# Message passing and routed experts in one kernel: expert weights prepared first, expert tiles of the first six groups ahead of the rest

## The chip, the cores and the metric

One core of one Trainium2 chip runs one program. The metric is device microseconds of a whole execution; several executions are timed and their median is given. Engines: TensorE (PE; its weight loads are listed as PEld), VectorE (DVE), ScalarE (ACT), GpSimd (POOL) and SyncE (SP), each with its own instruction queue that runs strictly in order, and 16 DMA engines.

## The reference

64 graphs of 128 nodes, 128 features each: 8192 tokens. Two residual layers.

```
x = x + relu(LN(x) @ W_upd + mean_over_neighbours(adj, LN(x) @ W_msg) + bias)
t = LN(x)                                  # 8192 tokens x 128
p = softmax(t @ Wr + br); top 2 of 8 experts, weights p_a, p_b scaled to sum 1
h = gelu((LN(t) * ln_g[e] + ln_b[e]) @ W1[e] + b1[e])     # 128 -> 512
x = x + sum over the two experts of weight * (h @ W2[e] + b2[e])   # 512 -> 128
```

Each token has a lower and a higher expert index; the kernel calls them low and high.

## The kernel before, in words

**Stage A, the graph layer and the routing.** The 64 graphs are taken as 8 groups (STEPS) of 8 graphs; two groups make one of 4 batches. `stage_a(step)` (L240) writes every engine's queue by one loop over j from -4 to 11, in which each engine's own `step(j)` issues its share of the groups in flight. In step j TensorE turns group j+1 (`turn_normalized`, L674), makes its two projections (`products`, L685), turns the new rows of group j (`turn_rows`), makes the messages of group j+1 and the router's logits of group j. ScalarE copies results out of PSUM (L574, L538), normalizes (`normalize_again` L542, and L598 for the next group but one), and turns the adjacency into floats (L593). VectorE computes the new rows (`residual`, L1067), their statistics, the routing of a batch (`route`, L1131), each token's place in its expert's list (`places`, L1094), and the low halves of the normalized tokens (`low_of_tokens`, L1089). GpSimd takes a power for the softmax (L488) and scatters the rows of a group into the lists in DRAM, 8 indirect DMAs a group, 64 in all (`scatter`, L463). A batch's scatters wait for `places` of that batch, and `places` waits for the power.

**The expert weights.** W1 is loaded (L349), multiplied on TensorE by a matrix that holds the second layer's normalization gain and centring (`w1_products` L663, 8 experts, four at j = -1 and four at j = 0; the matrix is made by `w1_factors` L936 at j = -1), copied back by ScalarE (L606), its largest entry found (`largest_w1`, L958), and then W1 and W2 are split into a high and a low 16-bit half (L610, L612 on ScalarE; `low_halves` L1007 on VectorE at j = 6 to 9). `b2_rows` (L992) does the same for b2 on two partitions after stage A.

**The tile table.** After the last batch `tails` (L1181) and the code from L1248 compute on VectorE which 128-row tile of which list each slot reads: first all low lists, expert by expert, in 70 slots (SLOTS), then all high lists. TensorE turns four columns of it (L777); VectorE writes it as integers (L1294 to L1298, semaphore `tab_ready`). A high tile must come at least 16 slots (RING) after the low tiles whose rows it contains; if the order doesn't give that, a `gap` of empty slots is put in, and slots beyond 140 (USUAL) run in a branch of their own, `RARE`, pair by pair. SP and ScalarE write a block of padding rows behind each list's end (`pad_tails`, L322).

**Stage B, the experts.** Slots are taken two at a time (a pair; 69 pairs here). SP loads the two tiles' rows into a ring of 16 slots that reuses the row buffer SR (`load`, L368). TensorE turns them (`turn`, L788), VectorE copies them out (`keep`, L1315), TensorE runs the first product in three 16-bit parts (`up`, L812: 24 matmuls), ScalarE takes gelu and the high half (L624, L630), VectorE the low half (`low_half`), TensorE runs the second product two pairs later (`down`, L827), VectorE adds into the rows (`combine`, L1307), and GpSimd writes each tile back: low tiles into the high lists (`pass_on`, L492), high tiles to the output (`store`). A ring slot is loaded again only when its tile has been written back (L375). Before the first load SP waits for every scatter, for the padding and for the table:

```
for n in range(STEPS - SLOTS_SR, STEPS):
    landed(sp, n)
sp.wait_ge(padded[0], 16 * E)
sp.wait_ge(tab_ready, 7)
```

Of the kernel before, what the change touches and what calls it, by code (L numbers as in the profile page):

```python
# [11 lines left out]
P = 128  # L12
# [7 lines left out]
G = 8  # L20
# [26 lines left out]

LAG = 2
# [25 lines left out]
def moe_gnn(nc, x, adj, W_msg, W_upd, bias, Wr, br, ln_g, ln_b, W1, b1, W2, b2, out):  # L74
    ctx = ExitStack()
    with ctx:
# [6 lines left out]
        rows = nc.dram_tensor("rows", (PAD_SEG + P, ROW), F32, kind="Internal").ap()  # L83

# [6 lines left out]
        expert = sb("expert", [P, 2, E], F32)  # L91
# [24 lines left out]
        b2row = sb("b2row", [2, E, D], F32)  # L116
        b2s = sb("b2s", [E, D], F32)
        b2hi = sb("b2hi", [2, E, D], F16)
        b2t = sb("b2t", [P, E, D], F16)
        halfsel = sb("halfsel", [2, 1], F32)  # L120
        ones2 = sb("ones2", [P, P], F16)
        amax = sb("amax", [P, 3], F32)
        amax_all = sb("amax_all", [P, 3], F32)
# [32 lines left out]
        cnti = sb("cnti", [P, LISTS], I32)  # L156
        ntf = sb("ntf", [P, 2, E], F32)
        inc = sb("inc", [P, 2, 2, E], F32)
        tw = sb("tw", [P, 3, 2, E], F32)
# [8 lines left out]

# [6 lines left out]
        b2sc = XNT[0:2].rearrange("p h n -> p (h n)").rearrange("p (e n) -> p e n", e=E)  # L175
        b2hi32 = UH[0:2].rearrange("p g d -> p (g d)")[:, 0:E * D].rearrange("p (e n) -> p e n", e=E)


        R = SR[:].rearrange("p r g c -> p (r g) c")[:, 0:RING]
# [18 lines left out]
        w1_in, w2_in = sem("w1_in"), sem("w2_in")  # L198
# [24 lines left out]
        weights_ready = sem("weights_ready")  # L223
# [9 lines left out]
        N_GNN_W = 8  # L233
# [18 lines left out]
        UH_BANK = (2, 0, 1, 2)  # L252

# [77 lines left out]
        def _(sp):  # L331
# [17 lines left out]
            sp.dma_start(w1f[:], W1.rearrange("e d h -> d e h")).then_inc(w1_in, 16)  # L349
            for e in range(2):  # L350
                sp.dma_start(w2f[:, e * 4:(e + 1) * 4], W2[e * 4:(e + 1) * 4].rearrange("e (c p) d -> p e c d", p=P))\
                    .then_inc(w2_in, 16)
# [5 lines left out]

            sp.wait_ge(consts, N_CONSTS)
# [23 lines left out]

            for i in range(TURNS):
                load(*at(i))
            all_pairs(sp, load, load_high, TURNS)
# [20 lines left out]
        def _(pool):  # L407
# [19 lines left out]

            const(pool.memset(tri[:], 1.0))
# [10 lines left out]
            for k in range(2):  # L439
                const(pool.memset(last_of[k], 0.0))  # L440
# [4 lines left out]
            const(pool.affine_select(out=jmat[:], in_=ident[:], compare_op=ALU.not_equal, fill=-1.0, base=1 - P,  # L445
                                     pattern=[[0, P]], channel_multiplier=1))
            for k in range(2):
                const(pool.tensor_copy(last_of[k][:, :, P - 1], ident[0:E, k * HE:(k + 1) * HE]))
            const(pool.iota(rev[:], pattern=[[0, BG], [-1, E]], base=E, channel_multiplier=0,
                            allow_small_or_imprecise_dtypes=True))  # L450
            const(pool.iota(expert[:], pattern=[[0, 2], [1, E]], base=0, channel_multiplier=0,
                            allow_small_or_imprecise_dtypes=True))
            const(pool.iota(rowb[:], pattern=[[SEG, LISTS]], base=0, channel_multiplier=0,
                            allow_small_or_imprecise_dtypes=True))
            const(pool.iota(halfsel[:], pattern=[[0, 1]], base=0, channel_multiplier=1,
# [20 lines left out]

            def step(j):
                if group(j):
                    tokens_of(j)
                if j == 2:  # L480
                    pool.wait_ge(amax_in, 1)
# [36 lines left out]
        def _(act):  # L518
            act.dma_start(wgnn[:, 0:D], W_upd).then_inc(gnn_w, 16)
            act.dma_start(wgnn[:, D:], W_msg).then_inc(gnn_w, 16)  # L520
            act.dma_start(b2s[:], b2).then_inc(gnn_w, 16)
# [5 lines left out]
            act.dma_start(b2row[:], b2.rearrange("(o e) d -> o e d", o=1).partition_broadcast(2)).then_inc(gnn_w, 16)  # L527
            act.wait_ge(consts, N_EARLY)
            nc.scalar.activation(warm[:], euler[:, 0:1], ACT.Sqrt)
            act.dma_start(small_rows[0:E, :], ln_g).then_inc(ffn_w, 16)  # L530
            act.dma_start(small_rows[E:2 * E, :], ln_b).then_inc(ffn_w, 16)
            act.dma_start(b1row[:], b1).then_inc(ffn_w, 16)
# [35 lines left out]

            def step(j):
# [18 lines left out]
                if group(j + 2):  # L588
                    n = j + 2
                    act.wait_ge(adj_in[n % 2], 16 * (n // 2 + 1))  # L590
                    if n >= 2:
                        act.wait_ge(msg_done, 3 * (n - 1))
                    nc.scalar.activation(AF[:, n % 2], ADJ[:, n % 2], ACT.Copy).then_inc(adj_f32, 1)  # L593
# [7 lines left out]
                if j < 0 and has_roots(j):  # L601
                    roots(j)
# [789 lines left out]
```

## Time and profile before

| | us |
|---|---|
| median of 3 runs | 485.13 (480.61, 485.13, 487.26) |
| the profiled execution | 480.16, of which its span 478.3 |
| busy in the span: PE, DVE, ACT, POOL | 367.9, 299.2, 268.4, 219.4 |
| chain that ended last, by engine | PE 61%, ACT 11%, DVE 8%, POOL 8%, waiting to issue 8%, DMA 2% |

The page's second part, 40 slices of 12 us each, shows the two stages and what lies between them:

```
PE   1939999978987934010599999999999999999771
POOL 5000000021686447876045665556565665656534
```

The digits are tenths of a slice's time in which the engine was busy. Stage A is slices 0 to 16, stage B slices 19 to 39; in slices 14 to 18 TensorE does little and GpSimd works on.

### The profile page before, as it was taken

What the parts mean: (1) busy time and instruction counts of PE and PEld (TensorE: products, weight loads), DVE (VectorE), ACT (ScalarE), POOL (GpSimd) and SP (SyncE); (2) the same over time, 40 slices, a digit from 0 to 9 for tenths busy, and PEclk for the clock granted to TensorE, in tenths of its full rate; (3) what the DMA queues carried; (4) which work ended last, traced back from release to release, by engine and by line L of the source; (5) the groups of instructions that cost most, each with busy time, mean ns of one, the idle gap of its engine ahead of it and who ended that gap; (6) DMA issues with size and microseconds to landing.
All of it is one profiled execution on the core that took longest, in us unless ns stands there. A gap on an engine that the chain in (4) does not pass through costs nothing.

```text
span 478.3 us, 13299 instructions
## 1 busy us (share of the span) xinstructions
PE 367.9 (77%) x4398; PEld 309.8 (65%) x4399; DVE 299.2 (63%) x931; ACT 268.4 (56%) x377; POOL 219.4 (46%) x246
## 2 busy tenths in 40 slices
PE   1939999978987934010599999999999999999771
PEld 1512647666665723000598989989898989899771
DVE  5469071999995699850265675656666667666631
ACT  4231548669569747000276667666676767677630
POOL 5000000021686447876045665556565665656534
PEclk9975799779678855555599999999999999999987
DMA  8921030213222022622536455545454443444201
GB/s 263 382 72 44 2 88 0 87 46 110 83 81 102 13 80 80 237 102 102 147 106 183 136 177 159 165 155 164 145 146 114 122 127 107 132 120 126 75 24 30
DMA packets 50069, 55.42 MB, mean 116 GB/s; under 512 B 6579, under 2 KB 42837, under 8 KB 50032
## 3 DMA queue, kind: packets, MB, share of 16 engines
q1 hardware_dynamic: 39760, 32.33, 23.7%
q0 software_dynamic: 8608, 21.51, 12.5%
q10 hardware_dynamic: 1664, 1.13, 0.8%
q8 instruction: 18, 0.29, 0.3%
q14 instruction: 19, 0.16, 0.1%
HBM read 31.42 MB, written 24.60 MB: 117 GB/s over the span
## 4 chain that ended last, share of the span: by engine, by line
PE 61%; ACT 11%; issue 8%; DVE 8%; POOL 8%; DMA 2%; SPq 0%; POOLq 0%; DVEq 0%; ACTq 0%
PE zz L820 8%; PE zz L696 7%; POOL rows L468 7%; PE zz L822 6%; PE zz L821 6%; PE msg L838 6%; PE msg L836 6%; PE msg L837 6%; ACT XN L598 3%; ACT XT L547 3%; PE bank L794 2%; PE msg L833 2%; PE msg L794 1%; PE zz L682 1%; DVE st L1028 1%
## 5 line engine op out<-in xcount | busy, mean ns | idle before, releaser
L624 ACT ACTIVATE zz<-zz,sc 128x1024 f32<-128x1024 f32 x69 | 75.1, 1088 | 116.9 <-PE zz L822 116.9
L820 PE MATMUL zz<-XN,w1h 128*128 128x128 f16 x552 | 101.3, 223 | 8.6 <-DVE XN L1317 4.2
L822 PE MATMUL zz<-XN,w1l 128*128 128x128 f16 x552 | 100.9, 222 | 0.0
L821 PE MATMUL zz<-XN,w1h 128*128 128x128 f16 x552 | 100.8, 222 | 0.0
L836 PE MATMUL msg<-w2h,w1f 128*128 x552 | 100.7, 221 | 0.0
L837 PE MATMUL msg<-w2l,w1f 128*128 x552 | 100.7, 221 | 0.0
L838 PE MATMUL msg<-w2h,ADJ 128*128 x552 | 100.7, 221 | 0.0
L496 POOL DMA_INDIRECT rows<-SR x70 | 68.6, 979 | 64.9 <-DVE SR L1312 54.1
L1304 DVE SCALAR_TENSOR_TENSOR ADJ<-zz,sc,w1f 128x1024 f16<-128x1024 f32 x69 | 88.0, 1275 | 12.2 <-ACT w1f L630 12.2
L504 POOL DMA_INDIRECT out_rows<-SR x68 | 66.5, 977 | 49.5 <-DVE SR L1312 37.7
L1312 DVE SCALAR_TENSOR_TENSOR SR<-msg,SR 128x128 f32<-128x128 f32 x138 | 41.9, 346 | 73.1 <-PE msg L838 72.0
L468 POOL DMA_INDIRECT rows<-SR,pos x64 | 65.0, 1016 | 38.3 <-DVE pos L1129 20.0
L630 ACT ACTIVATE w1f<-zz,sc 128x1024 f16<-128x1024 f32 x69 | 76.8, 1114 | 3.9
L820 PEld LDWEIGHTS zz<-XN,w1h 128*128 x552 | 54.7, 99 | 16.4 <-issue 8.9
L821 PEld LDWEIGHTS zz<-XN,w1h 128*128 x552 | 54.9, 99 | 0.0
L822 PEld LDWEIGHTS zz<-XN,w1l 128*128 x552 | 54.8, 99 | 0.0
L838 PEld LDWEIGHTS msg<-w2h,ADJ 128*128 128x128 f16 x552 | 54.4, 99 | 0.0
L837 PEld LDWEIGHTS msg<-w2l,w1f 128*128 128x128 f16 x552 | 54.4, 99 | 0.0
L836 PEld LDWEIGHTS msg<-w2h,w1f 128*128 128x128 f16 x552 | 54.3, 98 | 0.0
L696 PE MATMUL zz<-wgnn,XNT 128*128 128x256 f32 x128 | 50.6, 534 | 2.6 <-ACT XNT L574 1.4
L696 PEld LDWEIGHTS zz<-wgnn,XNT 128*128 128x128 f32 x128 | 30.4, 263 | 11.6 <-issue 4.0
L482 POOL PARTITION_ALL_REDUCE amax_all<-amax x1 | 0.4, 386 | 80.4 <-DVE amax L960 80.4
(208 smaller groups left out, 607.8 us busy)
## 6 DMA issues: line engine op xcount, KB each, us to landing
SR<-rows SPq DMA_DIRECT2D x138, 132.0 KB, 2.4
X<-in_x SPq DMA_DIRECT2D x8, 512.0 KB, 3.8
ADJ<-in_adj SPq DMA_DIRECT2D x8, 512.0 KB, 3.5
w1f<-in_L_ffn_W SPq DMA_DIRECT2D x1, 2048.0 KB, 10.4
rows<-SR POOLq DMA_INDIRECT x70, 2.8
out_rows<-SR POOLq DMA_INDIRECT x68, 2.5
rows<-padrow SPq DMA_DIRECT2D x8, 132.0 KB, 2.6
rows<-SR,pos POOLq DMA_INDIRECT x64, 2.4
```

The costliest lines, as they stand in the source:

```text
L468: pool.indirect_dma_start(rows[:, :], bass.IndirectOffsetOnAxis(ap=pos[:, b % 2, k:k + 1], axis=0), SR[:, n % SLOTS_SR, g, :], None).then_ ...
L496: pool.indirect_dma_start(rows[:, :], bass.IndirectOffsetOnAxis(ap=R[:, q, POSB:POSB + 1].bitcast(I32), axis=0), R[:, q, :], None, bounds_ ...
L624: nc.scalar.activation(zz[u % 2][:], zz[u % 2][:], ACT.Gelu, scale=sc[:, 2:3]).then_inc(g_ready, 1)
L630: nc.scalar.activation(hh[:, u % DEEP], zz[u % 2][:], ACT.Copy, scale=sc[:, 5:6]).then_inc(hh_ready, 1)
L696: mm(to[:, g * 2 * D:(g + 1) * 2 * D], XNT[:, k // 2, col:col + P], wgnn[:], start=(g == 0), stop=False)
L820: mm(z, wh, xt[:, u % DEEP, 2 * k], start=True, stop=False)
L821: mm(z, wh, xt[:, u % DEEP, 2 * k + 1], start=False, stop=False)
L822: last = mm(z, w1l[c][:, bass.ds(ex[k], 1), :], xt[:, u % DEEP, 2 * k], start=False, stop=True)
L836: mm(y, hh[:, u % DEEP, at_c], w2h[c][:, bass.ds(ex[k], 1), :], start=False, stop=False)
L837: mm(y, hh[:, u % DEEP, at_c], w2l[c][:, bass.ds(ex[k], 1), :], start=False, stop=False)
L838: last = mm(y, hl[:, u % DEEP, at_c], w2h[c][:, bass.ds(ex[k], 1), :], start=False, stop=(c == C - 1))
L1304: stt(hl[:, u % DEEP], zz[u % 2][:], sc[:, 5:6], hh[:, u % DEEP], ALU.mult, ALU.subtract)\
```

## The change

Five edits, all in the order of work; what is computed is the same.

1. **w1 first.** W1 is loaded in four pieces right behind the first x, each with its own semaphore. The small weights for the factor matrix go first on ScalarE's queue and first in GpSimd's constants. `w1_factors` moves from j = -1 to j = -3; the products are made for experts 0 and 1 at j = -2, 2 to 4 at j = -1, 5 to 7 at j = 0. The search for the largest entries is cut in pieces by expert and spread over j = -2 to 1.
2. **Three lists of tiles.** The table has, for every expert: the whole tiles that the first six groups (FIRST = 6) fill alone, then the rest of the low list, then the high list. SP's first loads wait only for the table and for the scatters of the first six groups; 16 slots are loaded, then come all 14 padding writes (ScalarE writes none now), then the wait for the last 16 scatters, then the other loads. The ring moves to row buffers 2 and 3.
3. **The order around the end of stage A.** `places(2)` comes ahead of the last group's statistics; `low_of_tokens(5)` behind it. The table is computed by VectorE as soon as the totals are there, ahead of `places(3)`, with the four w2 low halves in between. The last power moves on GpSimd from behind group 4's scatters to behind group 5's. TensorE's `turn(1)` waits for `places(3)`, `down(0)` for w2 and b2.
4. **Splitting the weights.** w1's halves at j = 3 to 6 (ScalarE) and 4 to 7 (VectorE); w2's high halves at j = 7 and 8. ScalarE's adjacency copy moves from behind the tokens' high halves to right behind the XNT copies.
5. **b2.** Four small VectorE operations on eight partitions at j = 4; SP writes the two halves to DRAM and reads them back as two rows.

```diff
@@ sync
-            for n in range(2):
-                load_x(n)
-                load_adj(n)
+            load_x(0)
+            for k in range(HE):
+                sp.dma_start(w1f[:, 2 * k:2 * k + 2], W1[2 * k:2 * k + 2].rearrange("e d h -> d e h"))\
+                    .then_inc(w1_in[k], 16)
+            load_adj(0)
+            load_x(1)
+            load_adj(1)
...
+            sp.wait_ge(b2_ready, 2)
+            for k in range(2):
+                sp.dma_start(b2parts[k], b2half[:, k]).then_inc(b2_out, 16)
+            sp.wait_ge(b2_out, 32)
+            sp.dma_start(b2t[0:2], b2parts[:, :, :]).then_inc(b2_in, 16)
...
-            sp.wait_ge(fill_ready, 1)
-            pad_tails(sp, 0, E - 1, padded[0])
-            for n in range(STEPS - SLOTS_SR, STEPS):
+            for n in range(FIRST):
                 landed(sp, n)
-            sp.wait_ge(padded[0], 16 * E)
             sp.wait_ge(tab_ready, 7)
...
             for i in range(TURNS):
                 load(*at(i))
+            sp.wait_ge(fill_ready, 1)
+            pad_tails(sp, 0, E - 1, padded[0])
+            pad_tails(sp, E + 1, LISTS, padded[1])
+            for n in range(FIRST, STEPS):
+                landed(sp, n)
+            sp.wait_ge(padded[0], 16 * E)
@@ gpsimd
             def scatter(n):
                 b = n // PAIR
                 pool.wait_ge(pos_ready, b + 1)
+                pool.wait_ge(xlow_ready, n + 1)
...
-                if b is not None:
-                    pool.wait_ge(gap_ready, b + 1)
-                    pool.tensor_tensor(rt[:, 7], euler[:], rt[:, 6], ALU.pow).then_inc(ex_ready, 1)
+                if b is not None and b < BATCHES - 1:
+                    power(b)
+
+                if j == STEPS + 1:
+                    power(BATCHES - 1)
@@ scalar
+                if group(m) and group(j + 2):
+                    adjacency(j + 2)
...
+                if j == -2:
+                    adjacency(0)
+                    keep_w1(FIRST_EXPERTS[0])
...
-                if 5 <= j < 5 + C:
-                    c = j - 5
+                if 3 <= j < 3 + C:
+                    c = j - 3
...
+                if STEPS - 1 <= j <= STEPS:
+                    for c in range((j - STEPS + 1) * 2, (j - STEPS + 2) * 2):
+                        nc.scalar.activation(w2h[c][:], w2f[:, :, c], ACT.Copy, scale=sc[:, 4:5])\
+                            .then_inc(w2_high, 1)
...
-            act.wait_ge(fill_ready, 1)
-            pad_tails(act, E + 1, LISTS, padded[1])
@@ tensor
-                if -1 <= j <= 0:
-                    w1_products(range((j + 1) * 4, (j + 2) * 4))
+                if -2 <= j <= 0:
+                    w1_products(FIRST_EXPERTS[j + 2])
...
+                if isinstance(i, int) and i == 1:
+
+                    pe.wait_ge(pos_ready, BATCHES)
@@ vector, step(j)
+                if j == -3:
+                    w1_factors()
...
                 if group(j):
                     residual(j)
+                if end:
+                    places(batch(j, 3), Nothing())
+                    low_of_tokens(j - 2)
...
                 if b == BATCHES - 1:
-                    tails()
-                if b is not None:
+                    table()
+                    for c in range(C):
+                        w2_low(c)
+                if b is not None and not end:
                     places(b, stats1)
...
+                if 4 <= j < 4 + C:
+                    w1_low(j - 4)
+                if j == 4:
+                    b2_rows()
-                if group(j - 1):
+                if group(j - 1) and j != STEPS - 2:
                     low_of_tokens(j - 1)
```

`table()` holds what stood in `tails` and from L1248 on, for three lists in place of two, with some seven more small operations.

## Rows read from the trace of the kernel before

**Rows 1.** Windows: stretch, length; busy PE, PEld, DVE, ACT, POOL; clock; DMA share, GB/s.
```profile
25.00:33.00 8.00, 0.28 (x3) 0.09 (x1) 4.71 (x29) 3.05 (x9) 0.00 (x0) 0.79 0.23 69
33.00:41.00 8.00, 7.99 (x8) 2.00 (x8) 6.84 (x34) 0.60 (x1) 0.00 (x0) 0.50 0.22 66
...
190.00:230.00 40.00, 3.49 (x38) 2.31 (x36) 17.93 (x59) 2.18 (x3) 28.12 (x26) 0.50 0.41 142
```
**Rows 2.** Chain that ended last, 185 to 260: start, length, what.
```profile
190.89 3.13 POOL rt L488
...
224.39 2.43 DMA rows<-SR,pos
...
232.02 0.59 PE bank L794 x4
```
**Rows 3.** One line, L468: shortest, median, longest in ns; then issue to landing.
```profile
L468 POOL DMA_INDIRECT rows<-SR,pos x64: 956/960/1737, 117.2 to 224.4; - x64
...
DMA to landing us min/median/max: 2.4/2.4/4.4
```
**Rows 4.** Timeline of TensorE, 0 to 98: start, length, line, what.
```profile
10.46 0.25 PE L656 MATMUL bank<-ident,small_rows 16*128 16x16 f32 x1 [10.46 <-DMA b1row<-in_L_ffn_b]
...
33.01 2.08 PE L671 MATMUL bank<-w1f,w1h 128*128 128x512 f32 x2 [7.72 <-DVE w1h L947]
...
59.88 1.02 PE L671 MATMUL bank<-w1f,w1h 128*128 128x512 f32 x2
...
70.88 1.95 PE L682 MATMUL zz<-ident,XN 128*128 128x128 f32 x8
```
**Rows 5.** Timeline of VectorE, 0 to 98.
```profile
31.30 0.18 DVE L941 COPY small_cols<-bank 128x24 f32<-128x24 f32 x1
...
83.07 4.41 DVE L960 TENSOR_REDUCE amax<-w1f 128x1 f32<-128x4096 f32 x1
```
**Rows 6.** Timeline of ScalarE, 150 to 240.
```profile
149.17 1.05 ACT L593 ACTIVATE AF<-ADJ 128x1024 f32<-128x1024 int32 x1
...
170.75 3.19 ACT L547 ACTIVATE XT<-SR,nm,r 128x128 f32<-128x128 f32 x8 [2.60 <-DVE nm L1062]
...
177.67 1.06 ACT L567 ACTIVATE XTT<-zz 128x512 f32<-128x512 f32 x2
```
**Rows 7.** Timeline of TensorE, 150 to 240.
```profile
178.31 3.59 PE L730 MATMUL zz<-small_cols,XTT 128*128 128x8 f32 x16 [2.24 <-ACT XTT L567]
```
**Rows 8.** Timeline of VectorE, 150 to 240.
```profile
166.11 1.22 DVE L1092 TENSOR_TENSOR SR<-XT,SR 128x1016 f16<-128x1016 f32 x1 [3.18 <-ACT SR L586]
...
169.65 0.24 DVE L1045 RECIPROCAL inv<-root 128x16 f32<-128x16 f32 x1
...
174.93 1.64 DVE L1028 BATCH_NORM_STATS2 st<-SR 128x6 f32<-128x128 f32 x8
...
184.23 0.28 DVE L1134 TENSOR_TENSOR L<-zz,r 128x128 f32<-128x128 f32 x1
...
191.14 1.28 DVE L1011 SCALAR_TENSOR_TENSOR w2l<-w2f,sc,w2h 128x1024 f16<-128x1024 f32 x1
192.34 0.17 DVE L1183 COPY cntf<-zz 128x16 f32<-128x16 f32 x1
...
198.74 0.23 DVE L1248 TENSOR_SCALAR cnti<-cnti 128x16 int32<-128x16 int32 x1
...
206.39 0.13 DVE L1298 TENSOR_SCALAR tiles_used<-inc 1x1 int32<-1x1 f32 x1
```
**Rows 9.** Timeline of GpSimd, 170 to 260.
```profile
173.53 0.96 POOL L468 DMA_INDIRECT rows<-SR,pos  x1 [0.30 <-issue]
```
**Rows 10.** One line, L794, 254 to 259: shortest, median, longest, first and last start.
```profile
L794 PE MATMUL msg<-ident,SR x4: 219/220/220, 254.7 to 254.8; 128*128 128x128 f16 x4
```
**Rows 11.** Page: costliest groups (busy, mean ns; idle before); DMA issues (us to landing).
```profile
L496 POOL DMA_INDIRECT rows<-SR x70 | 68.6, 979 | 64.9 <-DVE SR L1312 54.1
...
rows<-SR POOLq DMA_INDIRECT x70, 2.8
```

More of the change, by code:

```diff
@@ new lines, in table @@
+                done.wait(m)
+                m = done(nc.vector.tensor_copy(inc[:, 0], ntf[:]))
+                done.wait(m)
+                a, s = 0, 1
+                while s < E:
+                    done(tt(inc[:, 1 - a, :, s:], inc[:, a, :, s:], inc[:, a, :, :E - s], ALU.add))
+                    m = done(nc.vector.tensor_copy(inc[:, 1 - a, :, :s], inc[:, a, :, :s]))
+                    done.wait(m)
+                    a, s = 1 - a, 2 * s
+                last = inc[:, a]
+                m = done(tt(tw[:, 0], last, ntf[:], ALU.subtract))
@@ new lines, in table @@
+                done.wait(m)
+                m = done(tt(tw[:, 2], expert[:], tw[:, 1], ALU.mult))
+                done.wait(max(mt, mb))
+                mt = done(tt(tw[:, 0], tw[:, 0], base3[:], ALU.add))
+                done.wait(mt)
+                mt = done(stt(tw[:, 0], tw[:, 0], float(PAD_SEG), tw[:, 1], ALU.subtract, ALU.mult))
+                done.wait(mt)
+                low, high = slice(0, 2), slice(2, 3)
+                for f, (of, part) in enumerate(((2, low), (2, high), (0, low), (0, high))):
+                    m = done(nc.vector.tensor_reduce(fld[:, f:f + 1], tw[:, of, part].rearrange("p r e -> p (r e)"),
+                                                     AX.X, ALU.add))
@@ new lines, in table @@
+                done.wait(m)
+                ts(fld[:, 2:4], fld[:, 2:4], float(PAD_SEG), None, ALU.add).then_inc(fld_ready, 1)
+                m = done(nc.vector.memset(experts[:], 0))
+                done.wait(m)
+                v.wait_ge(fld_row, 4)
+                for r, first, slots in ((0, 0, SLOTS), (1, SLOTS, TILES - SLOTS)):
+                    a, b = first // 2, (first + slots) // 2
+                    of = bank[5][0:1, r * P:r * P + slots].rearrange("o (t k) -> o t k", k=2)
+                    nc.vector.tensor_copy(tile_row[:, a:b], bank[5][0:1, (2 + r) * P:(2 + r) * P + slots]
+                                          .rearrange("o (t k) -> o t k", k=2)).then_inc(tab_ready, 1)
+                    nc.vector.tensor_copy(experts[:, a:b, 0:2], of).then_inc(tab_ready, 1)
+                    nc.vector.tensor_copy(experts[:, LAG + a:LAG + b, 2:4], of).then_inc(tab_ready, 1)
@@ L1188, in _ @@
+                ts(tiles_used[:], last[0:1, 2, E - 1:E], float(SLOTS), None, ALU.add).then_inc(tab_ready, 1)
             class Nothing:
@@ L1251, in _ @@
-            done.wait(m)
-            m = done(nc.vector.tensor_copy(inc[:, 0], ntf[:]))
-            done.wait(m)
-            a, s = 0, 1
-            while s < E:
-                done(tt(inc[:, 1 - a, :, s:], inc[:, a, :, s:], inc[:, a, :, :E - s], ALU.add))
-                m = done(nc.vector.tensor_copy(inc[:, 1 - a, :, :s], inc[:, a, :, :s]))
-                done.wait(m)
-                a, s = 1 - a, 2 * s
-            last = inc[:, a]
-            m = done(tt(tw[:, 0], last, ntf[:], ALU.subtract))
@@ L1271, in _ @@
-            done.wait(m)
-            done(ts(tw[:, 1], tw[:, 0], tcol[:, 0:1], None, ALU.is_le))
-            m = done(ts(tw[:, 2], last, tcol[:, 0:1], None, ALU.is_gt))
-            done.wait(m)
-            m = done(tt(tw[:, 1], tw[:, 1], tw[:, 2], ALU.mult))
-            mt = done(ts(tw[:, 0], tw[:, 0], tcol[:, 0:1], -float(P), ALU.subtract, ALU.mult))
-            done.wait(m)
-            m = done(tt(tw[:, 2], expert[:], tw[:, 1], ALU.mult))
-            done.wait(mt)
-            mt = done(tt(tw[:, 0], tw[:, 0], two(rowb[:]), ALU.add))
@@ L1298, in _ @@
-            ts(tiles_used[:], last[0:1, 1, E - 1:E], float(SLOTS), None, ALU.add).then_inc(tab_ready, 1)
-            b2_rows()
-            v.wait_ge(tab_ready, 7)
             def low_half(i, u):
```

256 lines of the change are left out of this document (136 added, 120 removed).

## The prediction

> **What bounds the kernel now.** I read the slices first, to see where TensorE, 77% busy over the span, is not: at the start, and for 40 us between the two stages. The windows give sizes: 3.49 us of work in the 40 from 190 to 230, and 0.28 in the 8 from 25 to 33 [rows 1]. The chain of waits says what runs in the hole: GpSimd's power at 190.89, then 24 scatters back to back, the last landing at 226.8, then row loads, and TensorE at 232.02 [rows 2]. VectorE had the tile table at 206.5 [rows 8], so for 18 us only scatters stood between table and experts. From then on pairs go at TensorE's pace: seven from 232.02 to 254.7, 3.24 each [rows 2, 10].
>
> At the head, the factor matrix waits until 31.30, by its place in VectorE's order [rows 5]; its inputs had landed by 10.46 [rows 4]. Then four experts' products fill TensorE from 33.01 on, eight instructions in 7.99 us and four to an expert, so 4.0 each, to 49.0, at a granted clock of 0.50; the other four, after 59.88, run at twice that rate [rows 1, 4].
>
> **Part 1: w1 first.** The products need the small weights, TensorE's small products (0.6) and VectorE's copy and factors (1.6, from 31.30 to just before 33.01). The small loads share the 16 DMA engines with the big ones; the last landed at 10.46 [rows 4] and there are still ten, so I keep that time: start at 12.4. Two experts at the lower rate, as at 33.01, which also follows an idle stretch, 8.0: 20.4. Then what ran from 11.1, behind the small products at 10.46, to 25.3 (turn, products and messages of group 0; the end is the 0.28 us in the window at 25): 14.2 with its waits, so 34.6. Three experts: before, those that followed products and messages ran at 1.02 for two instructions [rows 4], 2.1 an expert: 40.9. The work of step 0 from 49.0 to 59.88, 10.9: 51.8; the rest took 11.0 to the next turn at 70.88 with four experts and takes 8.9 with three: step 1 begins at 60.7, 10.2 earlier. The search over w1 stood on the chain in step 1 as one instruction of 4.41 [rows 5]; three experts of eight are 1.65 now, 2.7 saved. The other pieces and w2's lie where VectorE waits in steps -2 to 0. Sum 13. Bounds: if experts 2 to 4 run at the lower rate, 5.7 less, 7; if VectorE's pieces then push group 0's rows back by one more of 1.65, 5.5; if those 14.2 lose their waits and part of the lower rate, 16.
>
> **Part 2: ScalarE's adjacency copy.** 0.95 between the tokens' high halves and the normalizing of the next group but one [rows 6]; moved to where ScalarE waits for TensorE. It helps where that chain sets the step, twice I think, 1.9; elsewhere VectorE is full.
>
> **Part 3: the end of stage A**, in times of before. VectorE waited 3.18 for ScalarE until 166.11, then 3.5 of low halves stood ahead of 169.65 [rows 8]. Now only one w1 half (1.2) does: 5.5 earlier, with part 2 7.4: 162.3. Roots and residual 5.3 (169.65 to 174.93): 167.6. `places(2)`: the power ended at 194.0, and by 198.74 both places and two weight halves of 1.2 were done [rows 2, 8], so 2.3: 169.9. The low halves 1.2, then ScalarE's eight normalizations 3.2 (VectorE's statistics run beside them): 174.3. The logits' copies began at 177.67, TensorE's logits ended at 181.9 [rows 6, 7]: 4.2 later, so routing starts at 178.6 in place of 184.23, 5.6 earlier. Routing to table: from 184.23 to 192.34 another 8.1 as an upper bound (two weight halves lie in it): 186.7. The table was 0.4 in `tails` plus 7.8 from 198.74 to 206.5; seven more small operations at 0.13, as the last one: 9.1 [rows 8]. `tab_ready` at 195.8.
>
> GpSimd: group 3's scatters ended at 174.5 [rows 9], 172.6 now. Each costs 0.96 and 0.30 of issue, over the 24 of the chain 1.3 [rows 2, 3]. Sixteen: 193.7; the power, which is moved past eight of them, 3.1: 196.8. That is no loss: VectorE is behind it, with the table and four w2 halves of 1.2, until 200.6. `places(3)`: 202.9. What queues behind it is the first `keep`; what else waits for it is `turn(1)`, so the first pair starts at 203.1 against 232.02, 29 earlier. The loads for it (table 195.8, 5 us to turn, as from 226.8 to 232.02) are in time.
>
> But the last 16 scatters then run until 223.9, in GpSimd's queue ahead of every write-back. Eight pairs fit in the ring. `turn(8)` is wanted 22.7 after the first pair, at 225.8; its slot's second tile is written back from 225.2, 2.8 to land [rows 11], 3 to load: 231. The 14 paddings on SP end before that. TensorE stalls some 5 us; what is late next is nothing, as GpSimd's two write-backs of 0.98 plus 0.30 a pair are below 3.24. So `turn(8)` stands at 231 against 254.7: 23.7 gained. After the stall the clock may be low again; I take 2. Net 22. Bounds: 13, if the scatters slow (longest 1.74 [rows 3], against 0.96, for most of the 16); 27 without the stall.
>
> **Part 4.** w1 halves and b2's four operations add 2 to VectorE at j = 4, which has little slack: I take 1.4. b2's trip through DRAM (three transfers of 2.4 to 4.4 by [rows 3]) ends 60 us before its use. The b2 work removed, the 5 us behind 206.5, lay under scatters: nothing. The number of pairs stays 69: I counted on the reference's inputs 67 low tiles, 45 of them in the first list, and 67 high.
>
> **Sum.** 13 + 22 - 1.4 = 34 off the profiled execution's 480.2: 446. That execution was 5 us under the median shown, so I say 448.
>
> **A rule against it.** VectorE's work on experts now runs beside 16 scatters. Write-backs ran beside that same work at 0.979 on average [rows 11], scatters alone at 0.96: no slowing, and the sum stays 448. The page SBUF — State Buffer of the Trainium skill (section SBUF: two separate sides) says GpSimd cannot write descriptors while a VectorE copy, cast or scalar operation in a two-port mode holds their shared port; by that rule each scatter could wait for such an operation, which is rival 1.
>
> **Rivals.**
> 1. *Scatters and experts get in each other's way* (the rule just named, or DMA traffic). Each of 16 waiting up to one VectorE operation of 1.28 [rows 8] adds up to 20 to GpSimd's end and to `turn(8)`: 455 to 468. Against it, the 0.979; for it, the single 1.74. 0.14.
> 2. *The head gives nothing.* Group 0 is put behind 8 us of products and the lower clock holds through experts 2 to 4; the steps behind are then set by VectorE. Head 3 in place of 13: 458. For it, 0.50 through all of 33 to 41 [rows 1]. 0.13.
> 3. *The change doesn't do what it says*: the first pair waits for the last power and `places(3)`, and if GpSimd's first 16 scatters end 10 later than I have, the last 16 do too, and the handover gives 12: 458; if the pairs in fact begin only behind them, about 5: 465. 0.07.
> 4. *Slower.* The rest of the low lists now starts after 45 slots, nearer to the high tiles that need it. I count the largest start of a rest list less that of its high list as 51; 51 + 16 - 70 = -3, so no gap. From a gap of 4 slots on, the branch `RARE` runs its eight pairs alone: at least 3.24 each, 26, with nothing overlapped about twice that, 52: 500. The inputs speak against it. 0.03.
>
> **How the numbers follow.** My forecast has 0.63, 437 to 457. Range 435 to 465: below, both upper bounds, 16 + 27; above, rivals 1 to 3, and the lower bounds of both terms at once (5.5 + 13). About 2% is what a measurement can tell from no change, that is 10 us. Faster: my case, rivals 1 and 2 and most of 3, 0.92; within 2%, 0.05; slower, rival 4, 0.03.
>
> **What would show it.** First `w1_products` near 12; step 1's turn near 60; table done before `places(3)`; first pair some 43 before 232; 16 scatters at 1.3 beside pairs 0 to 7; one stall of some 5 us at the ninth pair; 69 pairs. It is wrong if the first pair starts only behind the last scatter, or if step 1 begins at 68 or later.

## The result, and the profile after

The changed kernel takes 447.28 us (median of 4; 442.67 to 448.63) against 483.82 for the kernel before: a ratio of 0.9223, 95% interval [0.9142, 0.9304]. The prediction was 448. The profiled execution is the quickest of the four: 442.67 us, span 440.8, against 480.16 and 478.3.

First the end of stage A and the start of stage B. Windows of the changed kernel (stretch, length; busy PE, PEld, DVE, ACT, POOL; clock; DMA share, GB/s):

```profile
168.00:188.00 20.00, 3.58 (x39) 2.15 (x35) 13.99 (x60) 1.18 (x2) 14.89 (x10) 0.50 0.39 117
188.00:198.00 10.00, 8.81 (x114) 8.43 (x112) 3.75 (x5) 5.89 (x6) 7.64 (x8) 0.76 0.82 254
...
208.00:218.00 10.00, 5.22 (x68) 5.00 (x67) 3.72 (x6) 2.21 (x3) 7.66 (x8) 0.76 0.54 167
```

The hole of TensorE, 40 us in [rows 1], is 20 us long, and behind it is a new, small one (5.22 us of work in the ten from 208). The chain that ended last, of the same stretch (start, length, what), answers to [rows 2, 10]:

```profile
178.14 7.12 POOL rt L505
...
187.65 0.61 PE bank L839 x4
...
206.94 3.69 DMA rows<-SR,pos
...
212.50 2.36 DMA SR<-rows
...
215.15 0.59 PE msg L839 x4
```

The experts now wait for the last power and `places(3)`, not for scatters: `turn(1)` stands at 187.65, 44.4 earlier than the 232.02 of [rows 2]. The small hole is the ninth pair's: the last scatter lands 3.69 us after 206.94, SP loads only then, and `turn(8)` stands at 215.15, 39.5 earlier than in [rows 10]. At the end 37.5 is left.

TensorE's head (start, length, line, what; compare [rows 4]):

```profile
14.18 2.08 PE L712 MATMUL bank<-w1f,w1h 128*128 128x512 f32 x2 [1.82 <-DVE w1h L995]
...
31.70 1.02 PE L712 MATMUL bank<-w1f,w1h 128*128 128x512 f32 x2
...
47.07 1.02 PE L712 MATMUL zz<-w1f,w1h 128*128 128x512 f32 x2
...
55.85 1.66 PE L723 MATMUL zz<-ident,XN 128*128 128x128 f32 x8
```

Only the first two experts run at the lower rate (2.08 for two instructions, though the record of the granted clock says 1.00 from 14 to 20 as well); step 1's turn is 15.0 earlier. VectorE's end of stage A, answering to [rows 8]:

```profile
131.40 0.25 DVE L1094 RECIPROCAL inv<-root 128x16 f32<-128x16 f32 x1
144.98 0.25 DVE L1094 RECIPROCAL inv<-root 128x16 f32<-128x16 f32 x1
...
177.53 0.13 DVE L1300 TENSOR_SCALAR tiles_used<-inc 1x1 int32<-1x1 f32 x1
177.59 4.85 DVE L1060 SCALAR_TENSOR_TENSOR w2l<-w2f,sc,w2h 128x1024 f16<-128x1024 f32 x4
...
185.28 0.23 DVE L1145 TENSOR_SCALAR rt<-rt,sc 128x16 f32<-128x16 f32 x1 [2.84 <-POOL rt L505]
...
187.31 0.28 DVE L1178 TENSOR_REDUCE pos<-rk 128x16 int32<-128x128 f32 x1
```

The last line but one is what I had not foreseen: VectorE waits 2.84 us for a power on GpSimd that began at 178.14 and took 7.1. One line's instructions each (shortest, median, longest in ns), the power, the scatters and the write-backs, beside [rows 3, 11]:

```profile
L505 POOL TENSOR_TENSOR rt<-euler,rt x4: 3038/3044/7107, 82.9 to 178.1; 128x16 f32<-128x16 f32 x4
...
L494 POOL DMA_INDIRECT rows<-SR,pos x64: 956/960/2898, 101.0 to 206.9; - x64
...
L528 POOL DMA_INDIRECT rows<-SR x70: 977/979/997, 208.2 to 319.9; - x70
```

The other three powers took 3.04; the scatters' median is unchanged, and 69 pairs are run.

### The profile page after: what moved, and what is told of

It is laid out like the page before. It is cut to its first block, busy times and chain, and to the rows that moved or that the text cites. A ratio compares the mean times of both kernels' runs of the same rounds, so it can differ in the third digit from the quotient of the medians.

```text
span 440.8 us, 13335 instructions
## 1 busy us (share of the span) xinstructions
PE 356.9 (81%) x4399; PEld 305.1 (69%) x4400; DVE 296.9 (67%) x944; ACT 267.1 (61%) x377; POOL 226.3 (51%) x247
## 4 chain that ended last, share of the span: by engine, by line
PE 57%; DVE 13%; POOL 11%; issue 8%; DMA 5%; ACT 3%; ACTq 1%; POOLq 0%; SPq 0%; DVEq 0%
PE zz L865 8%; POOL rows L494 8%; PE zz L867 7%; PE zz L866 7%; PE msg L886 6%; PE msg L885 6%; PE msg L884 6%; PE zz L737 3%; POOL rt L505 2%; DVE UH L1131 2%; PE bank L839 2%; DMA X<-in_x 2%; PE msg L881 2%; PE msg L839 2%; DMA b2s<-in_L_ffn_b 2%
## 5 line engine op out<-in xcount | busy, mean ns | idle before, releaser
L865 PE MATMUL zz<-XN,w1h 128*128 128x128 f16 x552 | 102.3, 224 | 9.1 <-DVE XN L1390 4.6
L866 PE MATMUL zz<-XN,w1h 128*128 128x128 f16 x552 | 101.9, 223 | 0.0
L528 POOL DMA_INDIRECT rows<-SR x70 | 68.6, 980 | 44.4 <-DVE SR L1385 32.4
L494 POOL DMA_INDIRECT rows<-SR,pos x64 | 67.7, 1057 | 37.4 <-DVE pos L1178 19.1
L737 PE MATMUL zz<-wgnn,XNT 128*128 128x256 f32 x128 | 43.2, 468 | 1.5 <-ACT XNT L616 1.5
L737 PEld LDWEIGHTS zz<-wgnn,XNT 128*128 128x128 f32 x128 | 26.1, 227 | 9.1 <-ACT XNT L616 2.6
```

The costliest lines, as they stand in the source:

```text
L737: mm(to[:, g * 2 * D:(g + 1) * 2 * D], XNT[:, k // 2, col:col + P], wgnn[:], start=(g == 0), stop=False)
L865: mm(z, wh, xt[:, u % DEEP, 2 * k], start=True, stop=False)
L866: mm(z, wh, xt[:, u % DEEP, 2 * k + 1], start=False, stop=False)
```

## The experiments

Times of whole executions differ by some us from run to run, so the traces were read by three marks as well: step 1's turn on TensorE, the inverse roots of step 6 on VectorE (150.47 before, 131.40 after), and the end of the span; "rest" is the end less the roots. From a0 on, each row is the changed kernel or an edit of it; e2 and e3 alone alter anything ahead of the roots.

| | median us | ratio to before [95%] | step 1's turn | roots 6 | rest |
|---|---|---|---|---|---|
| before | 482.8 to 483.8 | | 70.88 | 150.47 | 327.8 |
| changed | 447.28 | 0.9223 [0.9142, 0.9304] | 55.85 | 131.40 | 309.4 |
| a0_again | 445.75 | 0.9196 [0.9154, 0.9238] | 58.91 | 134.78 | 309.6 |
| e1_wait_all | 465.63 | 0.9592 [0.9509, 0.9676] | 60.73 | 136.54 | 329.8 |
| e2_head_back | 461.14 | 0.9539 [0.9468, 0.9611] | 71.41 | 147.47 | 308.3 |
| e3_adj_back | 450.24 | 0.9323 [0.9245, 0.9402] | 60.65 | 136.92 | 309.5 |
| e4_w2_late | 441.94 | 0.914 [0.9066, 0.9214] | 58.27 | 134.03 | 304.8 |
| e5_reduce | 445.6 | 0.9226 [0.9177, 0.9274] | 58.19 | 134.71 | 309.8 |
| e6_power_early | 451.49 | 0.9351 [0.9302, 0.94] | 60.41 | 135.47 | 314.5 |
| e8_inter | 439.77 | 0.912 [0.9077, 0.9163] | 55.51 | 130.92 | 304.0 |
| e9_late_inter | 441.34 | 0.9133 [0.9093, 0.9173] | 60.59 | 135.88 | 303.1 |
| e10_lead | 444.17 | 0.9199 [0.9163, 0.9236] | 58.12 | 133.75 | 308.1 |
| e11_late_six | 439.6 | 0.9097 [0.9058, 0.9135] | 56.21 | 131.85 | 300.2 |
| e12_lead_six | 442.96 | 0.9144 [0.9096, 0.9192] | 61.26 | 136.97 | 304.6 |

**a0_again**, the changed kernel unaltered.

> The changed kernel once more, unaltered, beside the three others on the same chip. In the traces so far the stretch from the inverse roots of step 6 to the end was 309.4 and 309.5 us in the changed kernel and in e3_adj_back, while these roots stood anywhere from 130.92 to 136.92 with the same head, and step 1's turn from 55.51 to 60.73. Theory (the head's length goes with the granted clock in its first 60 us, the rest is fixed): 309.5 again, step 1's turn between 55 and 61; median 447 plus or minus 2. Rival: the stretch behind step 6 varies as well, by over 1 us.

Rest 309.6 against 309.4: these two agree to 0.2. The head can't: over the eleven traces whose instructions ahead of the roots are the same (all rows but before, e2 and e3), step 1's turn lies from 55.51 to 61.26, mean 58.55. The four above 60 (e1, e6, e9 and e12) are those in which the granted clock fell to between 0.80 and 0.86 in the stretch from 30 to 40, from 40 to 50 or in both; in the other seven it was 1.00 in both.

**e1_wait_all: SP's early loads taken back.**

```diff
-            for n in range(FIRST):
+            sp.wait_ge(fill_ready, 1)
+            pad_tails(sp, 0, E - 1, padded[0])
+            pad_tails(sp, E + 1, LISTS, padded[1])
+            for n in range(STEPS - SLOTS_SR, STEPS):
                 landed(sp, n)
+            sp.wait_ge(padded[0], 16 * E)
             sp.wait_ge(tab_ready, 7)
...
```

> The changed kernel, in which SyncE, as before, writes the paddings and waits for all 64 scatters ahead of its first row load; the three lists, the order of the table and the head stay. Theory (the early loads are what part 3 gives): the first turn stands 5.2 us behind the last scatter's landing (before: 226.8 to 232.02; in the changed kernel the last scatter lands at 210.6), at 215.8 in place of 187.65, and the ninth pair's turn at 238.5 in place of 215.15, 23.4 later; with no stall there and so no second start at a low clock, some 2 us come back: 21 us slower than the changed kernel, 464 us. Rival (the earlier table and places, and the head, give it all; the loads would be hidden anyway): under 5 us, 447 or less.

The chain of e1:

```profile
212.15 2.44 DMA rows<-SR,pos
...
217.55 2.16 DMA SR<-rows
...
219.85 0.59 PE bank L837 x4
```

As in [rows 2], the experts begin 5.3 us behind the last landing (214.59 to 219.85). The rest grows by 20.4 (21 was expected), to 2.0 more than that of the kernel before. So part 3 lives on the loads that don't wait for the last 16 scatters; with these loads held back, the earlier table and places buy nothing.

**e2_head_back.**

```diff
-        FIRST_EXPERTS = (range(0, 2), range(2, 5), range(5, 8))
+        FIRST_EXPERTS = (range(0, 0), range(0, 4), range(4, 8))
@@ sync: w1's loads behind x 0 and 1 and their adjacency
@@ vector
-                if j == -3:
-                    w1_factors()
...
                 if j == -1:
+                    w1_factors()
...
```

> The changed kernel with the head as before: w1's load behind the first x and adjacency, the factor matrix at j = -1, products of four experts at j = -1 and four at j = 0; the search for the largest entries stays cut in pieces. Theory: step 1's turn goes from 55.85 back to near 70, and the inverse roots of step 5 (118.90 in the changed kernel) to near 133; everything behind moves by the same, 13 to 15 us: 456 to 459. Rival (the prediction's 10.2 for the products, the rest from elsewhere, because VectorE sets the later steps): 7 to 11 us, 450 to 454. Rival (the head gives nothing, stage A is set by VectorE's work from step 1 on): under 3 us.

TensorE of e2:

```profile
33.53 2.07 PE L711 MATMUL bank<-w1f,w1h 128*128 128x512 f32 x2 [6.84 <-DVE w1h L994]
...
71.41 1.95 PE L722 MATMUL zz<-ident,XN 128*128 128x128 f32 x8
```

The head of [rows 4] is back, and the roots of step 6 go to 147.47, 16.1 behind those of the changed kernel's trace and 13.3 behind the mean of the eleven (134.2); the medians differ by 13.9. The theory's 13 to 15 us hold, though not its 456 to 459 (the median is 461.14). Since e2 leaves the search for the largest entries in pieces, this prices the products' place alone.

**e3_adj_back.**

```diff
-                if group(m) and group(j + 2):
-                    adjacency(j + 2)
...
+                    if n >= 1:
+                        adjacency(n)
```

> The changed kernel with ScalarE's adjacency copy back behind the tokens' high halves, ahead of the next normalizing. Theory (the copy stood on the chain in two steps, 0.95 each): 2 us slower. What the trace of the changed kernel suggests (step 6 gained 4.3 us more than step 5): up to 5 us slower, with the loss appearing between the inverse roots of step 5 and those of step 6. Rival (VectorE sets those steps): no difference, and the times of the inverse roots stay within 0.5 us.

From step 2's roots to step 6's e3 takes 61.02 us (75.90 to 136.92), the changed kernel 61.30 (70.10 to 131.40), and the rests are 309.5 and 309.4: nothing from step 2's roots on, as the rival said, and nothing between steps 5 and 6 either (12.48 and 12.50). Yet whole executions are longer than those of the unaltered kernel, by 3.0 us in the medians, and by 4.5 beside a0, whose interval (up to 0.9238) lies below e3's (from 0.9245). In the trace that lies ahead of step 2's roots, where e3 moves the first copies too. TensorE of e3, and one of its windows:

```profile
35.64 2.08 PE L712 MATMUL bank<-w1f,w1h 128*128 128x512 f32 x2
...
60.65 1.95 PE L723 MATMUL zz<-ident,XN 128*128 128x128 f32 x8
```

```profile
30.00:40.00 10.00, 10.00 (x29) 3.91 (x28) 5.38 (x24) 5.74 (x14) 0.00 (x0) 0.77 0.18 52
```

The fifth expert ran at the lower rate (2.08; 1.12 in the changed kernel), at a granted clock of 0.77 where that showed 1.00. e1, e9 and e12, which don't touch the adjacency, have step 1's turn as late. So one trace doesn't tell whether the edit makes the head late or chance did; that is open.

**e4_w2_late.**

```diff
                 if b == BATCHES - 1:
                     table()
-                    for c in range(C):
-                        w2_low(c)
...
             keep(0, 0)
+            for c in range(2):
+                w2_low(c)
...
                 pair_low(*at(i))
+                if i == 0:
+                    for c in range(2, C):
+                        w2_low(c)
```

> The changed kernel, with VectorE's four low halves of w2 (1.2 us each) moved from behind the table to behind the last places: two behind the first keep, two behind the second. In the changed kernel the last power on GpSimd took 7.11 us (178.14 to 185.25) while VectorE ran these four; the other powers took 3.04. Theory (these four hold GpSimd up): the power takes 3.0 to 3.2, places are done some 4 us earlier, the first turn stands near 183.6, and the 16 scatters end 4 us earlier; the ninth pair is set by them, so the whole is 4 us shorter. Rival (the power is long by its place, whatever VectorE does): 7.1 again, and no gain.

GpSimd's power and the second turn in e4:

```profile
180.81 2.94 POOL L505 TENSOR_TENSOR rt<-euler,rt 128x16 f32<-128x16 f32 x1
```

```profile
187.65 0.59 PE L839 MATMUL bank<-ident,SR 128*128 128x128 f16 x4 [0.90 <-DMA SR<-rows]
```

The power is short, the second turn 2.6 earlier counted from the roots (53.6 in place of 56.2); not 4, as the row loads are now the last to come. At the ninth pair the chain now goes through GpSimd's write-back (from 208.77, landed 2.78 later) and no longer through the last scatter. The rest is 4.6 shorter.

**e5_reduce.** Does any VectorE work hold the power up?

```diff
@@ vector, beside e4's edit
-                        w2_low(c)
+                        done(nc.vector.tensor_reduce(st1[:, c, 0:1], w2f[:, 2 * c:2 * c + 2]
+                                                     .rearrange("p e c d -> p (e c d)"), AX.X, ALU.max))
```

> As e4_w2_late (the four low halves of w2 behind the first two keeps), but where they stood VectorE runs four reductions of 1024 elements from one operand in SBUF, about as long (1.2 us each by the 0.675 of 512 elements), whose results nobody reads. So VectorE is as busy beside the last power as in the changed kernel, but with one input. Theory (what holds the power up is VectorE's operation with both inputs in SBUF): power 2.9 to 3.1 us, the first VectorE instruction of the last places waits for VectorE's own work, not for GpSimd; places end 2.5 to 3 us earlier than in the changed kernel, counted from the inverse roots of step 6. Rival (any VectorE work on SBUF holds it up): power about 7.1 and VectorE waiting 2.8 for it, as before.

VectorE, then GpSimd in e5:

```profile
181.24 4.58 DVE L1343 TENSOR_REDUCE st<-w2f 128x1 f32<-128x1024 f32 x4
...
188.30 2.46 DVE L1060 SCALAR_TENSOR_TENSOR w2l<-w2f,sc,w2h 128x1024 f16<-128x1024 f32 x2
```

```profile
180.52 2.94 POOL L505 TENSOR_TENSOR rt<-euler,rt 128x16 f32<-128x16 f32 x1
...
188.33 2.15 POOL L494 DMA_INDIRECT rows<-SR,pos  x1 [4.88 <-DVE pos L1178]
```

2.94 beside four reductions: not any work. But the power began 0.72 us ahead of them here, which by e10 would be enough by itself; so e5 alone doesn't settle the kind of operation. The places end 2.9 earlier, as expected, yet the rest is not shorter: the halves now stand beside the first scatters (2.15 for one, in place of 1.04), and the wait at the ninth pair is 6.44 in place of 4.76. Its turn still comes 1.1 earlier counted from the roots; 1.5 are lost behind it.

**e6_power_early.**

```diff
-                if b is not None and b < BATCHES - 1:
+                if b is not None:
                     power(b)
-
-                if j == STEPS + 1:
-                    power(BATCHES - 1)
```

> The changed kernel with the last power back behind group 4's scatters, ahead of group 5's; the w2 halves stay ahead of the last places. Counted with the inverse roots of step 6 at 131.40 as in the changed kernel. Theory: the power no longer starts beside the w2 halves and takes about 3.0; group 5's scatters and with them SyncE's first loads move 3 us back (180.6 to 183.6), the first turn to 186.4; places run right behind the halves, done at 184.8; the 16 scatters start 3 us earlier and the ninth pair's turn stands 3 us earlier, at 212: 2 to 3 us shorter. Rival (the loads set the pace and the scatters behind them do not): turns 3 us later all along, 2 to 3 us longer.

Wrong side: 5.1 longer. VectorE, GpSimd and SP's queue in e6:

```profile
181.73 4.85 DVE L1057 SCALAR_TENSOR_TENSOR w2l<-w2f,sc,w2h 128x1024 f16<-128x1024 f32 x4
```

```profile
172.08 2.96 POOL L505 TENSOR_TENSOR rt<-euler,rt 128x16 f32<-128x16 f32 x1
...
181.62 5.79 POOL L494 DMA_INDIRECT rows<-SR,pos  x1 [0.30 <-issue]
```

```profile
193.10 9.63 SPq L390 DMA_DIRECT2D SR<-rows  x12
```

The power is short, but the four halves meet one of group 5's scatters, which takes 5.79 in place of 0.96: 4.83 more, the halves' 4.85. SP's first loads wait for that group and come at 193.1, not at the 187.7 that 183.6 means here, with the roots 4.1 later. So an indirect scatter is held as the power is, and this one had begun 0.11 us ahead of the first half; in the changed kernel it is the power that meets the halves, which costs less.

**e8_inter.**

```diff
+        AHEAD = G
@@ sync, behind the 14 paddings
+            for i in range(TURNS, TURNS + AHEAD):
+                load(*at(i))
             for n in range(FIRST, STEPS):
                 landed(sp, n)
@@ gpsimd, scatter(n)
                 for g in range(G):
+                    if n == STEPS - 1:
+                        pass_on(*at(g))
...
```

> The changed kernel, in which GpSimd alternates: the write-backs of pairs 0 to 7 stand each ahead of one of group 7's eight scatters, not all behind the 16; SyncE loads pairs 8 to 15 ahead of its wait for the last scatters (all of them are whole tiles of the first list). Theory (the stall at the ninth pair is the 16 scatters standing ahead of the first write-back): pairs keep their pace, the ninth pair's turn stands 22.3 us behind the second's as in e1_wait_all (219.85 to 242.08), at 210 in place of 215.15, ScalarE does not run dry behind it, the granted clock stays 1.00 from 210 to 220: 5 to 7 us shorter, median near 441. Rival (the stall is the row loads' transfer time, or TensorE is held elsewhere): the stall stays at 4 to 5 us; then under 2 us. Rival (SyncE's later loads queue behind others and stall a later pair): gain given back at pairs 16 to 20.

The ninth pair in e8:

```profile
210.30 0.38 PE L844 MATMUL msg<-ident,SR 128*128 128x128 f16 x4 [0.63 <-DMA SR<-rows]
```

The stall is 0.63 in place of 4.76, 23.1 behind the second turn (27.5 before this edit), and the rest 5.4 shorter, with a granted clock of 1.00 all through 200 to 220. The earlier loads and the alternating write-backs were not run apart.

**e9_late_inter**, both edits.

> e4_w2_late and e8_inter together. Theory: they are independent, as one moves the second turn (2.6 us earlier, counted from the inverse roots of step 6) and the other removes the stall behind it (5 to 7 us): 8 to 9 us shorter than the changed kernel, median near 438. Rival: e4's gain lay only in the scatters' end, which no longer decides once the stall is gone; then no better than e8_inter alone.

6.3, not 10: the gains don't add. Against e8 the rest is only 0.9 shorter, and the medians (441.34 and 439.77) show no gain over it, as the rival had it. SP's queue, then the ninth pair, in e9:

```profile
198.79 12.54 SPq L337 DMA_DIRECT2D rows<-padrow  x14
212.40 22.58 SPq L391 DMA_DIRECT2D SR<-rows  x16
```

```profile
216.13 0.38 PE L844 MATMUL msg<-ident,SR 128*128 128x128 f16 x4 [4.24 <-DMA SR<-rows]
```

With the pairs earlier, SP's 14 paddings are the next thing ahead of the ninth pair's loads.

**e10_lead.** More work on VectorE, to let the power begin first.

```diff
                     table()
+                    done(nc.vector.tensor_reduce(st1[:, 0, 0:1], w2f[:, 0:2].rearrange("p e c d -> p (e c d)"), AX.X,
+                                                 ALU.max))
                     for c in range(C):
                         w2_low(c)
```

> The changed kernel with one reduction of 1024 elements (1.15 us by e5_reduce, one input, result unread) put ahead of the four w2 halves, which are otherwise where they were: VectorE does more work, not less. In the changed kernel the power began 0.55 us behind the first half and took 7.11; in e2_head_back it began 0.73 us ahead of it and took 2.94. Theory (what counts is which of the two engines begins first; GpSimd, once begun, is done with its operands): the power leads by 0.6 us, takes 2.9 to 3.1, the last places begin right behind the halves, 1.7 us earlier than in the changed kernel counted from step 6's inverse roots, and the second turn too: 1.5 to 2 us shorter from there to the end, 307.6. Rival (the power is held for whatever overlaps): it ends 2.8 us behind the last half again, and the whole is 1.1 us longer, 310.5.

VectorE and GpSimd in e10:

```profile
179.91 1.20 DVE L1342 TENSOR_REDUCE st<-w2f 128x1 f32<-128x1024 f32 x1
181.03 4.85 DVE L1060 SCALAR_TENSOR_TENSOR w2l<-w2f,sc,w2h 128x1024 f16<-128x1024 f32 x4
185.81 0.22 DVE L1145 TENSOR_SCALAR rt<-rt,sc 128x16 f32<-128x16 f32 x1
```

```profile
180.42 2.94 POOL L505 TENSOR_TENSOR rt<-euler,rt 128x16 f32<-128x16 f32 x1
```

With a lead of 0.61 the power takes 2.94, though the halves run beside 2.3 of it, and VectorE goes on without a wait. The second turn is 1.8 earlier from the roots (54.4), the rest 1.4 shorter than 309.5: an instruction of 1.2 us added, and the kernel is not longer. In whole executions that is too small to tell (0.9199 beside 0.9196).

**e11_late_six.** e9 with ten scatters first and seven paddings later.

```diff
-        AHEAD = G
+        AHEAD = G - 2
@@ sync
-            pad_tails(sp, E + 1, LISTS, padded[1])
             for i in range(TURNS, TURNS + AHEAD):
                 load(*at(i))
+                pad_tails(sp, E + 1 + i - TURNS, E + 2 + i - TURNS, padded[1])
+            pad_tails(sp, E + 1 + AHEAD, LISTS, padded[1])
@@ gpsimd
-                    if n == STEPS - 1:
-                        pass_on(*at(g))
+                    if n == STEPS - 1 and g >= G - AHEAD:
+                        pass_on(*at(g - (G - AHEAD)))
```

> e9_late_inter with two things more: ten scatters ahead of the first write-backs and six alternating (GpSimd waited 2.4 us for the first pair there), and seven of SyncE's 14 paddings moved behind later loads, one behind each of pairs 8 to 13 and the last behind these (in e9_late_inter the 14 paddings held SyncE until 211.3, and the ninth pair's rows were loaded at 212.4 only). Theory (the stall of 4.24 us at e9's ninth pair is SyncE's own queue): no wait over 1 us of TensorE on row loads between the second turn and 240; 303.1 us from step 6's inverse roots to the end become 300 to 301.5. Rival (GpSimd's queue is behind it all the same): a wait of 2 us or more at pairs 8 to 16, 302.5 or more.

TensorE's waits for row loads in e11 from 186 on (total, times, longest):

```profile
PE msg L845 <- DMA SR<-rows: 1.0, 1, 1.0
```

The stall is gone and the rest is 300.2, within what was expected: 9.4 less than in a0. Which of the two edits did it was not run apart. Timed side by side on one chip, 439.6 against 445.75, 0.9097 [0.9058, 0.9135] against 0.9196 [0.9154, 0.9238]: this version beats both kernels, by 6.2 us in the medians. Why the medians show less than the 9.4 is open. The trace is of e11's quickest execution: by the mean roots of the eleven traces (134.2), a rest of 300.2 and the 2.3 us that lie outside the span, I estimate 436.7 for a usual one, and the median is 439.6. So 9.4 is what one trace shows, and 6.2 what the executions show.

**e12_lead_six.**

> e10_lead with the alternating of e11_late_six (ten scatters, then six among the write-backs; seven paddings later). Theory: the 1.7 us of e10_lead at the second turn and the 5.4 of e8_inter add up: 302.2 us from step 6's inverse roots to the end. If e10_lead gives nothing: 304.

304.6, a miss by 2.4, and no better than the 304 for "nothing". TensorE in e12:

```profile
198.19 0.23 PE L871 MATMUL zz<-XN,w1h 128*128 128x128 f16 x1 [1.94 <-DVE ADJ L1385]
...
236.55 0.38 PE L845 MATMUL msg<-ident,SR 128*128 128x128 f16 x4 [1.27 <-DMA SR<-rows]
```

The second turn came as in e10 (54.5 from the roots), but TensorE waited 1.94 for VectorE's low half at the fourth pair (0.96 in e8) and 1.27 for rows at 236.55. No run tells these apart.

## Why the prediction was right, point by point

The sum holds in its two large terms. To step 5's roots it has 13 - 1.4 = 11.6; measured 14.8 in the changed kernel's trace (133.68 to 118.90) and 12.0 with the mean of the eleven. From there to the end it has 22; measured 22.7 (344.6 to 321.9). That 448 lies 0.7 from the median is luck: the sum is 34, the medians differ by 36.5, and of the 5 us by which the traced execution was under the median I added 2 without a reason.

- **Part 1, 13 us.** Right, and how much varies. The start was 14.18, not 12.4: the last small load ended later. What followed was quicker: 9.5 from the first turn (22.19) to the third expert (31.70) in place of 14.2, as group 0's products, which now follow 8 us of w1 products, took 1.13 for four instructions from the second on, in place of 1.97 to 2.08, and their wait of 1.12 is gone (the upper bound's case). The granted clock, recorded as 1.00 in both stretches, doesn't show the difference. So step 1's turn came 15.0 earlier in place of 10.2; but the mean of the eleven traces is 12.3 earlier, and e1, e9 and e12 stand within 0.6 of the 60.7 I had worked out. e2 prices the products' 10.2 at 13.3 to 16.1 by the roots. The search's 2.7 shows as 2.3: from step 1's turn to step 2's roots 16.52 before, 14.25 after.
- **Part 2, 1.9 us.** Not where I put it: from step 2's roots on, e3 shows nothing. Between steps 5 and 6 there was a gain (16.79 before, 12.50 after), but e3 and e2 have it too. VectorE ahead of step 6's roots, before and after:

```profile
149.31 1.24 DVE L1092 TENSOR_TENSOR SR<-XT,SR 128x1016 f16<-128x1016 f32 x1 [5.37 <-ACT SR L586]
```

```profile
130.27 1.22 DVE L1141 TENSOR_TENSOR SR<-XT,SR 128x1016 f16<-128x1016 f32 x1
```

Both are `low_of_tokens(4)`, which no edit moves; a wait of 5.37 us for ScalarE's high halves is gone. From its normalizing to the end of these halves ScalarE takes 15.9 us in both kernels, but it begins 5.1 ahead of step 5's roots in place of 0.3. Which edit brings that is open. Part 3 counts on the 1.9 and got it by luck: group 3's scatters end 40.8 us behind step 5's roots before, 38.2 after.
- **Part 3, net 22 us.** Right in mechanism (e1: 20.4 us hang on the early loads), with three errors that nearly cancel. Moving `low_of_tokens(5)` and a weight half away shows as 5.6 between the roots of steps 6 and 7 (19.18 before, 13.58 after), for 5.5. The table was done at 177.53 where I had 184.2 (195.8 less 13 and plus 1.4), from the gain in step 6 and the quicker head. The power, "no loss: VectorE is behind it", was one: VectorE's halves, which I had named as its cover, held it from 3.0 to 7.1. That took back 2.6 (e4's second turn), so `turn(1)` came at 187.65 where I had 191.5. And the ninth pair's stall was 4.76 for the 5 forecast, but in the chain its gate was the landing of the last scatter, which SP's wait names, and not the write-back. The write-back was close behind (issued at 208.20 and 209.50, the first landed at 211.01, the loads at 211.89 and 212.50), and in e4 and e5 it is the gate; e8 shows that both were due to the 16 scatters in front. Behind the stall 2.0 was lost, 39.5 to 37.5, the 2 taken for the clock. It is that in part: from the ninth turn to the end takes 223.6 before and 225.6 after, but also 224.2 in e1 and 224.6 in e8, which have no such stall.
- **Part 4, 1.4 us.** Right for its step: from step 4's roots to step 5's 14.39 before, 15.84 after. Another 1.1 was lost between the roots of steps 2 and 4 (31.89 to 32.96), which the sum has at nothing; no run tells what took it.
- **Rival 1** asked whether scatters and experts hinder each other. Beside pairs they don't: 0.96 a scatter, write-backs 0.979, as in [rows 11]. But VectorE's operations there take one input from PSUM. Beside operations whose two inputs both lie in SBUF, GpSimd is held, in stage A too. VectorE, then GpSimd in the changed kernel:

```profile
122.45 1.12 DVE L1131 SCALAR_TENSOR_TENSOR UH<-msg,dg,UH 128x128 f32<-128x128 f32 x4
123.61 0.69 DVE L1134 SCALAR_TENSOR_TENSOR SR<-UH,X 128x512 f32<-128x512 f32 x1
...
152.56 1.21 DVE L1141 TENSOR_TENSOR SR<-XT,SR 128x1016 f16<-128x1016 f32 x1
```

```profile
122.65 0.96 POOL L494 DMA_INDIRECT rows<-SR,pos  x1 [0.30 <-issue]
123.92 1.22 POOL L494 DMA_INDIRECT rows<-SR,pos  x1 [0.30 <-issue]
...
152.69 1.91 POOL L494 DMA_INDIRECT rows<-SR,pos  x1 [0.30 <-issue]
```

The first scatter stands beside operations with an input in PSUM (`msg`) and takes 0.96. The other two stand beside two SBUF inputs and end 0.84 and 0.83 us behind the operation's end; ten of the eleven scatters over 1.10 us in this trace end in this way, 0.83 to 0.85 behind. The single 1.74 of [rows 3] is another: it began at 180.03 and ended 0.83 behind a `low_of_tokens` that ran from 179.71 to 180.93. So the 0.979 told nothing about operations of this kind, and the halves are not special. No run moves one operand by itself. The page SBUF — State Buffer of the Trainium skill (section SBUF: two separate sides) says that a VectorE operation with two SBUF inputs also takes the shared port, though only against a GpSimd operation that reads SBUF, and that whoever starts first has it for the whole instruction while the other waits. The power agrees on who is held: 7.11 when 0.55 behind the halves, 2.94 when 0.61 ahead, 3.13 when 0.25 ahead of one in the kernel before [rows 2, 8]. But with the power ahead VectorE did not wait (4.85 in e10), and e6's scatter, 0.11 ahead, was held.
- **Rivals 2 to 4** did not come: the head gives 9.6 to 15.4 by step 1's turn in the eleven traces, the first pair doesn't wait for the last scatter, and there are 69 pairs.

## What to carry to other kernels

Work put into another engine's waiting time is not free until one has looked at what that engine has under way: the four halves were "cover" for the power and more than doubled it. When a wait on the critical path is taken away, list what else stands in the same queues ahead of the next use: here it was the last scatters, then SP's paddings, and each had to be moved before the next gain showed. Count a gain between two marks of the trace behind which nothing else changes; the whole time of a run hid effects of 3 us under a head that varies by nearly 6. And when a cost is read as nothing, see whether the operations beside it have their operands in the same memory as those that will stand there.

## What the hardware showed that I had not expected

- Four VectorE operations in a row, with both inputs in SBUF, let GpSimd in only behind the last of them: the power ended 2.8 us behind the halves (182.44 to 185.25), no sooner than if it had been issued there. It is not so for every row of them: e5's scatter of 2.15 ended at 190.48, ahead of the second of the two halves beside it (190.76). The other way round VectorE was not held: the halves took 4.85 in e10 as everywhere.
- The same head took from 55.5 to 61.3 us to step 1's turn, above 60 only where the granted clock fell below 1.00 between 30 and 50.
